# Ranks made on GpSimd, a side from ScalarE's Relu, tie marks of two heads in one operation, and batches written out

## The diff under test

All four batches are written out, so that waits compare with constants. `side` is now a Relu on ScalarE with the bias `reach`, larger than before by KEEP - 1; the marks of rank eight and the bounds of the rounds are shifted by the same amount. GpSimd adds side and positive to make `ranks`, in `flag`, ahead of the reduction. VectorE keeps, for the two tile kinds that are not in SEARCHED, the counting of signs, now ahead of `largest`. The tie marks of a slot's two heads are one operation over both.

```diff
-            for qt in range(QT):
-                tile((0, qt), (0, qt - 1) if qt > 0 else None, (0, qt - 2) if qt > 1 else None)
-            with eng.Fori(1, B - 1) as b:
-                b = Linear(b)
-                for qt in range(QT):
-                    tile((b, qt), *((b, qt - j) if qt >= j else (b - 1, QT + qt - j) for j in (1, 2)))
-            for qt in range(QT):
-                tile((B - 1, qt), *((B - 1, qt - j) if qt >= j else (B - 2, QT + qt - j) for j in (1, 2)))
+            for c in range(TILES):
+                tile(*(divmod(c - j, QT) if c >= j else None for j in range(3)))
...
+                pool.wait_ge(side_made, val(s + 1))
+                if qt in SEARCHED:
+                    pool.wait_ge(counted, val(4 * s + 4))
+                else:
+                    pool.wait_ge(tallied, val(2 * SLOTS * b + (SLOTS * (qt - 1) + p + 1)))
+                v.tensor_tensor(ranks[:, r, :], side[:, r, :], positive[:, r, :], ALU.add).then_inc(flag_made, 1)
                 pool.wait_ge(flag_made, val(s + 1))
...
                 nc.scalar.activation(turn_to[:, r, :], balance[:, r, :], ACT.Sign, bias=lean[:, qt:qt + 1]).then_inc(turn_made, 1)
+                nc.scalar.activation(side[:, r, :], balance[:, r, :], ACT.Relu, bias=reach[:, qt:qt + 1]).then_inc(side_made, 1)
...
-                def aside():
-                    dve.wait_ge(counted, val(4 * s + 2))
-                    wait(dve, flag_made, s)
-                    n["side"] = then(v.tensor_scalar(side[:, :], balance[:, r, :],
-                                                     early[:, 0:1] if qt == 0 else float(KEEP - W), float(1 - KEEP),
-                                                     ALU.add, ALU.max))
-
                 def largest():
+                    dve.wait_ge(s_ready, val(2 * s + 2))
                     wait(dve, exp_done, 2 * (s - 4) + 2)
                     then(v.tensor_reduce(neg_m[:, r, :], S_all[:, 2 * p % 8:2 * p % 8 + 2, 0:W], X, ALU.max, negate=True))
 
-                def ranked():
-                    if qt not in SEARCHED:
-                        for k in range(2):
-                            n["pos"] = then(v.tensor_scalar(mark_c[k][:, 0:W], signs[(2 * p + k) % 8][:, 0:W], 0.0, 0.0,
-                                                            ALU.is_lt, ALU.add, accum_out=positive[:, r, k:k + 1]))
-                        after(n["pos"])
-                    after(n["side"])
-                    dve.wait_ge(counted, val(4 * s + 4))
-                    wait(dve, flag_ready, 2 * (s - 3))
-                    v.tensor_tensor(ranks[:, r, :], side[:, :], positive[:, r, :], ALU.add).then_inc(flag_made, 1)
-
-                return [(2.1, aside), (2.2, largest), (2.7, ranked)]
+                def tally():
+                    dve.wait_ge(counted, val(4 * s + 2))
+                    wait(dve, flag_made, s - 3)
+                    for k in range(2):
+                        tallies = v.tensor_scalar(mark_c[k][:, 0:W], signs[(2 * p + k) % 8][:, 0:W], 0.0, 0.0,
+                                                  ALU.is_lt, ALU.add, accum_out=positive[:, r, k:k + 1])
+                    tallies.then_inc(tallied, 1)
+
+                return [(2.1, tally), (2.2, largest)] if qt not in SEARCHED else [(2.2, largest)]
...
-                    for k in range(2):
-                        dve.wait_ge(over_ready, val(2 * s + k + 1))
-                        n[k] = then(v.tensor_scalar(mark[k][:, 0:W], o[k][:, 0:W], 0.0, 2.0, ALU.is_equal, ALU.mult))
+                    h = 2 * p % 4
+                    dve.wait_ge(over_ready, val(2 * s + 2))
+                    n[0] = n[1] = then(v.tensor_scalar(mark_all[:, :, 0:W], over_all[:, h:h + 2, 0:W], 0.0, 2.0,
+                                                       ALU.is_equal, ALU.mult))
```

More of the change, by code:

```diff
@@ L140, in build @@
         y = [count[:, k, :] for k in range(2)]
-        mark = [sb(f"mark{k}", [P, T], BF16) for k in range(2)]
-        over = [sb(f"over{k}", [P, T], BF16) for k in range(4)]
+        mark_all = sb("mark", [P, 2, T], BF16)
+        mark = [mark_all[:, k, :] for k in range(2)]
+        over_all = sb("over", [P, 4, T], BF16)
+        over = [over_all[:, k, :] for k in range(4)]
         keep = [sb(f"keep{k}", [P, T], BF16) for k in range(2)]
@@ L148, in build @@
         neg_m48 = sb("grp_f", [P, 3 * NH])
-        early = sb("early", [P, 1])
+        reach = sb("reach", [P, QT])
         lean = sb("lean", [P, QT])
@@ L163, in build @@
         far = sb("far", [1, 4], mybir.dt.int32)
-        side = sb("side", [P, 2])
+        side = sb("side", [P, 4, 2])
         dist_of = sb("dist", [P, 2, 2, 8])
@@ L292, in build @@
         turn_made = sem("turn_made")
+        side_made = sem("side_made")
+        tallied = sem("tallied")
         sided_ready = sem("sided_ready")
@@ L407, in _ @@
             for dst, src in ((ident, "ident"), (ident_h, "ident_h"), (causal_h, "causal_h"), (same_head, "same_head"),
-                             (half, "half"), (eps, "eps"), (early, "early"), (lean, "lean"), (low, "low"),
+                             (half, "half"), (eps, "eps"), (reach, "reach"), (lean, "lean"), (low, "low"),
                              (drop, "drop"), (iota8, "iota8")):
@@ L452, in tile_io @@
                     store(c - 2)
[L454 to L461, removed]
+            for c in range(TILES):
+                tile_io(*divmod(c, QT), c < TILES - QT)
             spread_gates(TILES - 2)
@@ L1315, in load @@
                     settle()
-                    n["furthest"] = dve.value_load(far[0:1, r:r + 1], min_val=-T, max_val=T)
+                    n["furthest"] = dve.value_load(far[0:1, r:r + 1], min_val=0, max_val=T + 2 * KEEP)
                     wait(dve, found_ready, s)
@@ L1346, in rounds @@
                     after(at[0])
-                    with dve.If(n["furthest"] > 0):
+                    with dve.If(n["furthest"] > KEEP - 1):
                         for k in range(2):
@@ L1364, in rounds @@
                         noting(2)
-                        with dve.Fori(8, n["furthest"], 8):
+                        with dve.Fori(8 + KEEP - 1, n["furthest"], 8):
                             next_round()
@@ L1547, in host_constants @@
     c["eps"] = np.full((P, 1), EPS, np.float32)
-    c["early"] = np.where(i[:, None] < KEEP, -1.0e4, float(KEEP - P)).astype(np.float32)
+    c["reach"] = np.repeat((2.0 * KEEP - 1 - P * np.arange(1, QT + 1, dtype=np.float32))[None, :], P, axis=0)
+    c["reach"][:KEEP, 0] = -1.0e4
     c["lean"] = np.repeat((2.0 * KEEP - 1 - P * np.arange(1, QT + 1, dtype=np.float32))[None, :], P, axis=0)
@@ L1551, in host_constants @@
     c["drop"] = np.where(i[:, None] < KEEP, BELOW, 0.0).astype(np.float32)
-    c["iota8"] = np.repeat(np.arange(1, 9, dtype=np.float32)[None, :], P, axis=0)
+    c["iota8"] = np.repeat(np.arange(KEEP, KEEP + 8, dtype=np.float32)[None, :], P, axis=0)
     c["half"] = np.full((P, 1), -0.5, np.float32)
```

## The program it belongs to

```python
scores = jnp.einsum('bhqd,bhkd->bhqk', q, k) / math.sqrt(HEAD_DIM)
scores = jnp.where(causal[None, None], neg_inf, scores)
topk_vals, topk_idx = jax.lax.top_k(scores, k_keep)          # k_keep = 64
sparse_scores = _scatter_last(jnp.full_like(scores, neg_inf), topk_idx, topk_vals)
attn = jax.nn.softmax(sparse_scores, axis=-1)
out = jnp.einsum('bhqk,bhkd->bhqd', attn, v)
```

## Baseline

| | before |
|---|---|
| median of 3 (lowest, highest) | 1777.15 us (1774.6, 1780.16) |
| the profiled execution, its span | 1784.32 us, 1782.5 us |
| VectorE (DVE) busy | 1473.1 us, 83%, 3780 instructions |
| TensorE (PE) busy | 1332.9 us, 75% |
| ScalarE (ACT) busy | 1072.0 us, 60%, 2930 instructions |
| GpSimd (POOL) busy | 832.0 us, 47%, 1364 instructions |

### One profiled run, no edit

The page is one execution under the profiler, slowest core; times in us unless marked ns, Lnnn a source line. Parts: engine busy times, 40 slices in busy tenths (PEclk is TensorE's granted clock), DMA queues, the critical chain, the costliest instruction groups (busy, mean ns, idle before and its releaser), DMA issues. The chain is left out here.

```text
span 1782.5 us, 31214 instructions
## 1 busy us (share of the span) xinstructions
PE 1332.9 (75%) x6475; PEld 1041.0 (58%) x6475; DVE 1473.1 (83%) x3780; ACT 1072.0 (60%) x2930; POOL 832.0 (47%) x1364
## 2 busy tenths in 40 slices
PE   3377887786878797676587887787588889866585
PEld 2255665565767576554476766565466767655464
DVE  4789999998778899998968899899887788999811
ACT  1175675775667585773467666576466777766221
POOL 3435574542537565542345655453343646433222
PEclk7668888886789898796589988778678999887588
DMA  6000000000000000000000000000000000000000
GB/s 206 0 2 7 16 1 7 12 1 25 2 22 2 23 1 7 14 1 14 13 5 20 8 16 1 12 8 1 7 13 8 13 19 7 13 1 4 12 3 15
DMA packets 21896, 25.03 MB, mean 14 GB/s; under 512 B 3881, under 2 KB 19266, under 8 KB 21698
## 3 DMA queue, kind: packets, MB, share of 16 engines
q1 hardware_dynamic: 13840, 16.45, 3.0%
q10 hardware_dynamic: 7858, 6.46, 1.2%
HBM read 20.73 MB, written 2.17 MB: 13 GB/s over the span
## 5 line engine op out<-in xcount | busy, mean ns | idle before, releaser
L969 PE MATMUL psPU<-w_o,w_q 128*128 128x240 f32 x1024 | 305.6, 447 | 98.8 <-DVE keep L1303 98.7
L544 POOL TENSOR_TENSOR prob<-S_all,keep 128x128 f32<-128x128 f32 (+3 forms) x256 | 253.4, 1009 | 267.3 <-DVE keep L1303 260.2
L969 PEld LDWEIGHTS psPU<-w_o,w_q 128*128 128x128 f32 x1024 | 223.8, 233 | 162.3 <-issue 93.4
L950 PE MATMUL psSF<-k_t,q_h 128*128 (+4 forms) x512 | 229.9, 550 | 62.0 <-POOL q_h L535 40.2
L1289 DVE TENSOR_TENSOR_SCAN count<-mark 128x128 f32<-128x128 bf16 (+3 forms) x256 | 220.2, 900 | 0.1
L761 ACT ACTIVATE over<-S_all,thresh 128x128 bf16<-128x128 f32 (+3 forms) x256 | 141.6, 560 | 130.7 <-POOL thresh L571 106.5
L1036 PE MATMUL psC<-x_in,w 128*128 128x128 f32 x1024 | 164.8, 328 | 51.9 <-POOL x_in L586 51.9
L977 PEld LDWEIGHTS psO<-v_s,prob_t 128*128 128x128 f32 x1280 | 186.6, 221 | 17.0 <-issue 8.2
L571 POOL TENSOR_TENSOR thresh<-fetched,turn_to 128x2 f32<-128x2 f32 x96 | 32.9, 343 | 348.1 <-DVE fetched L1374 347.9
L1036 PEld LDWEIGHTS psC<-x_in,w 128*128 128x128 f32 x1024 | 156.4, 239 | 61.8 <-POOL x_in L586 33.6
L977 PE MATMUL psO<-v_s,prob_t 128*128 128x17 f32 (+1 forms) x1280 | 181.0, 279 | 3.5 <-ACT prob_t L793 3.1
(11 more groups left out here) (197 smaller groups left out, 2898.4 us busy)
## 6 DMA issues: line engine op xcount, KB each, us to landing
gate_b<-gate_rows SPq DMA_DIRECT2D x16, 512.0 KB, 3.7
w<-in_w ACTq DMA_DIRECT2D x2, 2048.0 KB
x_rows<-in_x SPq DMA_DIRECT2D x16, 128.0 KB, 2.1
out<-fin SPq DMA_DIRECT2D x16, 128.0 KB
x_n<-in_x_t SPq DMA_DIRECT2D x12, 128.0 KB, 3.6
w_qkv<-in_w_qkv SPq DMA_DIRECT2D x1, 768.0 KB, 5.8
prob_t<-in_x_t SPq DMA_DIRECT2D x4, 128.0 KB, 3.0
gate_b<-in_ctx_t ACTq DMA_DIRECT2D x4, 128.0 KB
```

Source lines behind the costliest of these rows:

```text
L544: nc.gpsimd.tensor_tensor(prob[k][:, 0:W], S[(2 * p + k) % 8][:, 0:W], keep[k][:, 0:W], ALU.mult).then_inc(prob_ready, 1)
L950: nc.tensor.matmul(out, q_h[h % 4][:, :], k_t[:, h // 8, ds(half_of(b) * T, W)], start=True, stop=False)
L969: nc.tensor.matmul(psP[:, 0:WARM], w_q2[:, 0, 0:P], w_o[:, 0, 0:WARM], start=True, stop=True)
```

## On the chip

Change in run time: -3.5%.

The changed kernel took 1718.47 us (1715.15 to 1719.1, four runs) against 1778.66 us for the kernel before (1774.6 to 1788.41, four runs: the three of the table ahead and one more): a ratio of 0.965, 95% interval 0.9608 to 0.9692. The forecast was 1705 us between 1665 and 1750. The profiled execution took 1718.24 us, its span 1716.5 us.

The account below looks back on a forecast made before the run. VectorE was taken to set the pace. Side 26 us, ranks 32 and marks 12 made about 70 us, constants another 5, so 75 saved and 1705 us forecast, between 1665 and 1750.

Parts of the forecast that it names:

- the 44 us each on ScalarE and GpSimd: 128 two-column operations arriving on each engine, 343 ns apiece: 44 us over four batches, 11 us a batch, hidden in idle time.
- the feared case: Ranks come behind GpSimd's large products, VectorE waits 0.8 us in each of 128 slots: 100 us lost, about 1805 us; slower 0.06.
- the loop priced at nothing to 10 us: Waits of the looped middle batches: constants in place of register arithmetic save nothing to 10 us, 5 us taken off.
- 12 us for merging the marks: Tie marks on VectorE: 128 of 256 operations' starts go, an estimated 0.1 us each, 12 us saved.
- The side was put at 26 us: Side operation leaving VectorE: about 535 ns busy in each of 128 slots, counted as some 0.2 us per slot, 26 us.
- the ranks' term: Ranks leaving VectorE: 37.6 us busy and 9.7 us waiting, mostly for tie counts; counted some 0.25 us per slot, 32 us.

## Afterwards

### Why the total came out near the forecast and the parts did not

**The main cause.** VectorE sets the pace, and the change took time out of its sequence in two ways. Two small operations in each of 128 slots (the side and the ranks) left it: with the batches only written out the kernel took 1755.35 us, with everything 1718.47, so these operations are worth 36.9 us (the merged marks, worth nothing by themselves, and the moved sign counts, not tried by themselves, are in that difference). And its waits compare with constants instead of with values from a register: writing the batches out, alone, gave 25.5 us (1780.89 to 1755.35); with VectorE's program alone written out it was 21.0 us. The whole change gave 60.2 us (1778.66 to 1718.47, a ratio of 0.965).

**Right: VectorE is the limit, and it hardly waits for what moved elsewhere.** The forecast took VectorE as the limit and held the 44 us each on ScalarE and GpSimd to be free. They measured 36.1 and 34.8 us, and the feared case, that VectorE would wait for ranks that GpSimd makes late, did not come: VectorE's waits have no row for GpSimd's reduction of the ranks, the idle time ahead of the operation that stands behind that wait (clearing `found`) is 6.3 us in all, against 3.0 with the batches only written out and 7.3 before, and every batch became shorter. VectorE's waits for other products of GpSimd grew, though, from 28.7 us (batches only written out) to 42.2, and ahead of the marks for ScalarE's `over` from 1.4 to 5.9.

**Wrong: the loop priced at nothing to 10 us, with 5 us put in the sum.** It measured 25.5 us by itself and 15.7 us beside the other parts. The step was to compare whole batches: "no emptier on VectorE than their neighbours seem to be". By busy time in windows of the kernel before, VectorE was idle for 54.7 and 53.4 us in the two looped batches, for 29.6 us in the first and 53.2 us in the last: batches differ in their work, and idle time for other reasons hides the loop's. It shows in one pair of operations that stands in every batch: from `wanted` to `keep` 0.04 us by the median where the program is written out, 0.14 us in the loop, both in the trace of before. 64 slots ran in the loop, with several such waits in each; at 25.5 us that is 0.4 us a slot, and VectorE's idle time in the two looped batches fell by 24.5 us (108.2 to 83.6) when they were written out.

**Wrong: 12 us for merging the marks.** Merged or not, the kernel takes the same time (1718.47 and 1716.68 us). The term counted starts saved, an estimated 0.1 us each that no run shows, and left out that two operations in a row overlap: the first running count began 0.08 us before the end of the second mark, since it needs the first alone. The merged mark has to end whole, and the count starts 0.03 us after it. From the start of the first mark to the start of the first count it is 0.34 us with two marks and 0.38 us with the merged one (medians): what a start saves is lost at the end.

**Too much for the ranks; the side uncertain.** The ranks were put at 32 us, and putting them back on VectorE cost 19.4 us. The side was put at 26 us; the runs bound it between 17.5 us (36.9 less 19.4) and 29.0 us (what putting it back on VectorE cost). For the pair that is 58 us forecast and 36.9 us measured. In the ranks' term the waiting was misread: 9.7 us of it stood before them, 7.3 of that behind the sign counts (the prediction has tie counts), and most of it was the loop's price. With the batches only written out, and the ranks still on VectorE, it is 2.5 us:

```profile
L1260 DVE TENSOR_TENSOR ranks<-side,positive 128x2 f32<-128x2 f32 x128 | 36.6, 286 | 2.5
```

For the side one example of some 0.2 us stood for 128 slots; in the mean it took up 0.52 us. What failed for the pair is that time taken up was read as time that comes free. Measured from the end of the operation before to its own end, in the four batches of the kernel only written out, side and ranks hold 100.7 us of VectorE's time (65.0 and 35.7), and the batches became 37.2 us shorter with the rest of the change (1555.0 to 1517.8 us). The remainder, some 63 us, came back at other operations, about 44 us of it as waiting: between these two kernels VectorE's busy time in the four batches fell by 75.1 us (1392.0 to 1316.9), and its idle time rose by 37.9 (163.0 to 200.9), with 6 us of waiting before side and ranks gone. Two of the rows where it grew, of the kernel only written out, then of the changed one:

```profile
L1439 DVE TENSOR_REDUCE m<-psC 128x16 f32<-128x1024 f32 x16 | 19.5, 1220 | 30.4 <-PE psC L994 30.4
L1381 DVE TENSOR_SCALAR x_all<-res,mv,rstd 128x256 f32<-128x256 f32 x31 | 18.4, 593 | 7.7 <-POOL rstd L540 7.6
```

```profile
L1442 DVE TENSOR_REDUCE m<-psC 128x16 f32<-128x1024 f32 x16 | 19.4, 1215 | 38.5 <-PE psC L1005 38.5
L1384 DVE TENSOR_SCALAR x_all<-res,mv,rstd 128x256 f32<-128x256 f32 x31 | 16.9, 545 | 18.0 <-POOL rstd L544 17.9
```

VectorE waited longer for a result of TensorE (`psC`) and one of GpSimd (`rstd`). That the ranks on GpSimd delay `rstd` is not borne out: with the side alone put back on VectorE, and the ranks left on GpSimd, that wait is 8.7 us.

The rest of what came back is operations that took longer. The largest is the one that joins scores and sides: 14.1 us more, 11.2 of it longer and the rest waiting. Its forms in the kernel before and in the changed one, by line (with the batches only written out the means are 875 and 464 ns):

```profile
L1358 DVE SCALAR_TENSOR_TENSOR count<-S_all,turn_to,sided 128x512 f32<-128x512 f32 x64 | 53.4, 874 | 0.8 <-DVE found L1318 0.5
...
L1358 DVE SCALAR_TENSOR_TENSOR count<-S_all,turn_to,sided 128x128 f32<-128x128 f32 x64 | 26.4, 453 | 0.6
```

```profile
L1349 DVE SCALAR_TENSOR_TENSOR count<-S_all,turn_to,sided 128x512 f32<-128x512 f32 x64 | 58.1, 947 | 1.6 <-DVE found L1309 1.6
L1349 DVE SCALAR_TENSOR_TENSOR count<-S_all,turn_to,sided 128x128 f32<-128x128 f32 x64 | 33.3, 559 | 3.0 <-DVE found L1309 2.4 <-ACT sided L774 0.5
```

The operation is the same, but it takes longer when GpSimd works beside it. At 512 columns it took 0.74 us whenever GpSimd was idle (737 to 753 ns), in the kernel before as in the changed one, and a mean of 0.99 us when GpSimd worked during it. That was so for 34 of 64 before, 35 with the batches only written out and 54 in the changed kernel; with the ranks put back on VectorE for 36, with the side put back for 46. Two examples of the changed kernel, from the timelines of VectorE and of GpSimd:

```profile
1109.43 1.41 DVE L1349 SCALAR_TENSOR_TENSOR count<-S_all,turn_to,sided 128x512 f32<-128x512 f32 x2 [0.20 <-DVE found L1309]
...
1122.59 2.40 DVE L1349 SCALAR_TENSOR_TENSOR count<-S_all,turn_to,sided 128x512 f32<-128x512 f32 x2 [0.21 <-DVE found L1309]
```

```profile
1109.41 0.21 POOL L560 TENSOR_TENSOR dist<-iota,ranks 128x16 f32<-128x16 f32 x1
1111.00 1.41 POOL L584 TENSOR_TENSOR x_in<-x_t,gate_b 128x256 f32<-128x256 f32 x2 [1.38 <-DMA gate_b<-gate_rows]
...
1120.83 2.05 POOL L536 TENSOR_TENSOR prob<-S_all,keep 128x384 f32<-128x384 f32 x2 [2.65 <-DVE keep L1294]
1122.84 1.60 POOL L506 TENSOR_TENSOR raw_n<-raw_n,top_n 128x512 f32<-128x512 f32 x1
```

The pair takes 1.41 us with GpSimd nearly idle and 2.40 us beside `raw_n`. The small side bore such delays too: two columns took 0.15 us at best and 535 ns in the mean. With the side gone, the operations behind it more often meet GpSimd's products. The Trainium skill, "SBUF — State Buffer", section "SBUF: two separate sides", has it that VectorE and GpSimd share a pair of ports under an exclusive lock: on VectorE's side it is taken by operations in a two-port mode, and by those with two inputs in SBUF against a GpSimd operation that reads SBUF; whichever of the two engines starts first holds it, and the other one waits. The two durations, 1.41 and 2.40 us, fit that. Such delays explain operations of VectorE that took longer, not by themselves the 44 us of waiting; how much of the 63 us they make was not tried. Apart from the joining operation and the two rows above, the return is spread over the running counts, 10.3 us more in all, and many operations with a few us each.

**So the total was nearer than its terms.** Forecast 75 us: 26 side, 32 ranks, 12 marks, 5 constants. Measured 60: 36.9 for side and ranks, nothing for the marks, and 25.5 for the constants taken first (15.7 taken last); these make 62.4, as the kernel before took 1780.89 us beside the written-out one and 1778.66 us beside the changed one. Terms too large by 21 and 12 us and one too small by 10 to 20 us partly cancelled, so that the total came within 14 us of the forecast is in part luck.

### What to carry to other kernels

Where an engine is the limit, look for the price of a loop in the gap between two operations that stand both in the loop and in a written-out batch: here 0.14 against 0.04 us, and 25 us over all such gaps; the other engines' loops cost no more than the noise. Do not price an operation by the time it takes up on the limiting engine: here 37 of 100 us that two operations held came free, and much of the rest came back as waiting for other engines and as delay beside GpSimd. And merging two operations pays nothing when a third could begin after the first of them.

### What the runs showed that was not expected

A single wait on a semaphore against a register's value, between two operations of VectorE, showed as 0.10 us more than one against a constant (0.14 against 0.04 us by the median of 32 slots in each batch), two in a row, before the ranks, as 0.19 us more (0.23 against 0.04 us by the median). What the record shows in the first of these gaps is the register instruction that works out the value: it begins 0.04 us after the end of the operation ahead. VectorE's program ran 1319 such instructions in the kernel before and 128 with the batches written out. On the other engines the same waits were nearly free: with VectorE alone written out 21.0 of the 25.5 us came. That these engines wait for VectorE anyway is the likely reason, and was not tried.

GpSimd seems to be delayed as well: in the trace of before the small `dist`, 16 columns, took 0.2 us in 109 of 128 slots and 0.50 to 0.79 us in the other 19, each of them beside a running count, `mag_n` or the operation that joins scores and sides. The marks' merging, 128 operations fewer on the limiting engine, moved the time by less than the interval.
